# Subtracting the row maxima of attention scores on DVE instead of in a PE product

## The edit

The maxima are now kept as plain f32, and `shift` moves from PE's order to DVE's: DVE adds the negated maxima to the scores as it reads them from PSUM, and writes the result to halves of `up` and `vp`, which the rotation of the next item uses later. The exponential reads those SBUF tiles. PE may write new scores to a bank as soon as DVE has done its `shift`; before, it waited for the exponential. DVE's maxima no longer wait for the PE product of two groups before.

```diff
-        negmax = sb("negmax", [P, 2, WINDOWS], F32R)
+        negmax = sb("negmax", [P, 2, WINDOWS])
...
+        def less_max(u):
+            return (up, vp)[u // 2][:, u % 2].rearrange("p t n -> p (t n)")
...
             # ScalarE, exponentials(it, u)
-                nc.scalar.activation(prob[:, u % 2, :], p_score[:, u % 2, :], ACT.Exp, scale=QK_SCALE).then_inc(exped, 1)
+                nc.scalar.activation(prob[:, u % 2, :], less_max(u), ACT.Exp, scale=QK_SCALE).then_inc(exped, 1)
...
             # DVE, highest(it, u)
                 dve.wait_ge(scored, k + 1)
-                if k >= 2:
-                    dve.wait_ge(shifted, k - 1)
...
+            def shift(it, u):
+                k = QUADS * it + u
+                dve.wait_ge(maxed, k + 1)
+                nc.vector.tensor_tensor(out=less_max(u).rearrange("p (c k) -> p c k", k=KEYS),
+                                        in0=p_score[:, u % 2, :].rearrange("p (c k) -> p c k", k=KEYS),
+                                        in1=negmax[:, u % 2, :].unsqueeze(2).broadcast_to([P, WINDOWS, KEYS]),
+                                        op=ALU.add).then_inc(shifted, 1)
...
             # DVE's order in an item
                     highest(it, 0)
+                    shift(it, 0)
                 if feeds:
                     nc.vector.tensor_tensor(out=x1, in0=p_att, in1=x[:, s, :], op=ALU.add).then_inc(x1_set, 1)
...
                     highest(it, 1)
+                    shift(it, 1)
                     denominators(it, 0)
                     highest(it, 2)
+                    shift(it, 2)
                     denominators(it, 1)
...
                     highest(it, 3)
+                    shift(it, 3)
                     denominators(it, 2)
                     denominators(it, 3)
...
             # PE, scores(it, j)
                 if j >= 2:
-                    pe.wait_ge(exped, QUADS * it + j - 1)
+                    pe.wait_ge(shifted, QUADS * it + j - 1)
...
-            def shift(it, u):
-                pe.wait_ge(maxed, QUADS * it + u + 1)
-                nc.tensor.matmul(p_score[:, u % 2, :].rearrange("p (c k) -> p c k", k=KEYS), ident_r[:],
-                                 negmax[:, u % 2, :].unsqueeze(2).broadcast_to([P, WINDOWS, KEYS]),
-                                 start=False, stop=True, skip_group_check=True).then_inc(shifted, 1)
...
             # PE's order in an item: the four calls of shift are gone
-                    shift(it, 0)
...
-                    shift(it, 1)
                     scores(it, 2)
...
                     turn_probs(it, 0)
-                    shift(it, 2)
                     scores(it, 3)
...
                     turn_probs(it, 1)
-                    shift(it, 3)
...
             # PE, before the mixing
-                    pe.wait_ge(exped, QUADS * (it + 1))
+                    pe.wait_ge(shifted, QUADS * (it + 1))
```

More of the change, by code:

```diff
@@ L1684, in _ @@
                     nc.tensor.matmul(p_mean, mean_w[:], xs2[:], start=True, stop=True).then_inc(meaned, 1)
-                if attends:
-                    shift(it, 0)
                 if prepares_ffn(it):
```

## The computation

```python
# per layer; x is (sequence, 256, 128), 16 heads of 64, windows of 32 tokens
q = rotate(l2norm(x @ Wq) * q_scale)
k = rotate(l2norm(x @ Wk) * k_scale)
sim = einsum('bhwie,bhwje->bhwij', bq, bk2) * 8.0       # keys: own window and the one before
sim = where(mask, -max_float, sim)
attn = softmax(sim, -1)                                  # exp(sim - rowmax) / sum
x = einsum('bhwij,bhwje->bhwie', attn, bv2) @ Wo + x
x = (a * gelu(gate)) @ W2 + b2 + x                       # a, gate from layernorm(x) @ W1 + b1
```

## Baseline

| | before |
|---|---|
| median of 3 runs | 662.47 us (660.67 to 708.51) |
| profiled execution | 660.34 us |
| span of its slowest core | 658.5 us |
| PE busy | 596.8 us (91%) |
| DVE busy | 443.1 us (67%) |
| ACT busy | 373.5 us (57%) |
| POOL busy | 328.2 us (50%) |

### Its profile

How to read it: one execution, slowest core, us unless ns; L and a number is a source line. 1 busy time by engine, 2 the same in 40 slices (tenths; PEclk the granted TensorE clock), 3 DMA queues, 4 the chain that set the end, 5 groups by cost and what they waited for, 6 DMA issues and landing times. The chain is left out here.

```text
span 658.5 us, 13963 instructions; the slowest of 8 cores (647.0 to 658.5 us)
## 1 busy us (share of the span) xinstructions
PE 596.8 (91%) x5162; PEld 461.1 (70%) x5162; DVE 443.1 (67%) x904; ACT 373.5 (57%) x730; POOL 328.2 (50%) x314
## 2 busy tenths in 40 slices
PE   7999998947789998999999999899998999989885
PEld 5766675736468786787867788587876878778663
DVE  4577746537538696776868778696885869768512
ACT  3576757524336663756647575565746667464512
POOL 2450000007428874578836778277763887447200
PEclk8799999978779999999999999999999999999968
DMA  8200000001432214231161302613035220302100
GB/s 209 76 1 2 2 1 1 2 0 33 135 126 68 62 34 134 128 98 33 48 230 36 110 1 78 218 37 93 3 97 196 65 67 24 106 1 77 53 0 17
DMA packets 32771, 44.48 MB, mean 68 GB/s; under 512 B 5312, under 2 KB 31680, under 8 KB 31936
## 3 DMA queue, kind: packets, MB, share of 16 engines
q1 hardware_dynamic: 32704, 43.59, 22.0%
HBM read 18.14 MB, written 0.26 MB: 28 GB/s over the span
## 5 line engine op out<-in xcount | busy, mean ns | idle before, releaser
L1149 POOL TENSOR_TENSOR f_sqs<-f_sq 128x256 f32<-128x256 f32 x96 | 78.3, 818 | 162.9 <-ACT f_sq L1229 161.4
L1159 POOL TENSOR_TENSOR f_rot<-f_up,f_vp 128x512 f32<-128x512 f32 x96 | 129.7, 1360 | 20.6 <-DVE f_laid_k L1394 19.1
L1648 PE MATMUL f_plast<-f_y_t,t_w_vo 128*128 128x256 f32 x384 | 92.8, 387 | 0.6 <-ACT f_y_t L1277 0.6
L1166 POOL TENSOR_TENSOR f_prob<-f_prob,f_rden 128x512 f32<-128x512 f32 x48 | 52.6, 1097 | 78.3 <-DVE f_rden L1416 78.1
L1383 DVE TENSOR_TENSOR f_up<-f_pqk,t_straight 128x512 f32<-128x512 f32 x96 | 65.7, 685 | 37.6 <-ACT f_sq L1229 25.0
L1648 PEld LDWEIGHTS f_plast<-f_y_t,t_w_vo 128*128 128x128 f32 x384 | 74.6, 195 | 12.0 <-ACT f_y_t L1277 1.4
L1229 ACT ACTIVATE f_sq<-f_pqk 128x512 f32<-128x512 f32 x96 | 57.2, 596 | 42.2 <-PE f_pqk L1537 41.0
L1535 PE MATMUL f_pqk<-f_xs_hi,t_wqk_hi 128*128 128x256 f32 x192 | 65.6, 342 | 0.0
L1384 DVE TENSOR_TENSOR f_vp<-f_pqk,t_crossed 128x512 f32<-128x512 f32 x96 | 65.1, 678 | 0.0
L1549 PE MATMUL f_plast<-f_sqs,t_head_ones 128*128 128x256 f32 x192 | 58.8, 398 | 4.8 <-POOL f_sqs L1149 4.8
L1630 PE MATMUL f_pscore<-f_prob_t,t_xw 64*128 64x256 f32 x384 | 57.1, 417 | 3.4 <-DVE f_y_t L1423 2.7
(11 more groups left out here) (177 smaller groups left out, 1246.1 us busy)
## 6 DMA issues: line engine op xcount, KB each, us to landing
t_raw<-w_layers SPq DMA_DIRECT2D x6, 2632.0 KB, 9.9
t_k_pairs<-f_laid_k SPq DMA_DIRECT2D x192, 64.0 KB, 2.0
t_q_pairs<-f_laid_q SPq DMA_DIRECT2D x96, 128.0 KB, 2.1
a_w<-w_attn SPq DMA_DIRECT2D x1, 576.0 KB, 6.1
t_trig<-consts SPq DMA_DIRECT2D x1, 512.0 KB, 6.2
a_x<-x SPq DMA_DIRECT2D x2, 128.0 KB, 3.7
out<-stream SPq DMA_DIRECT2D x1, 256.0 KB, 2.3
a_w<-w_attn SPq DMA_DIRECT2D x1, 196.0 KB, 4.1
```

The costliest lines, as they stand in the source:

```text
L1149: nc.gpsimd.tensor_tensor(out=sqs[:, m % 2], in0=sq[:, m % 2, 0], in1=sq[:, m % 2, 1], op=ALU.add)\
L1159: nc.gpsimd.tensor_tensor(out=rot[:, k % 3], in0=up[:, m % 2], in1=vp[:, m % 2, ::-1, :], op=ALU.add).then_inc(rotated, 1)
L1648: last = nc.tensor.matmul(p_att, w_vo[:, layer_of(it) % 2, head, :], y_t[:, head, :], start=(head == 0), stop=(head == HEADS - 1))
```

## On the chip

New time over old: 1.0061, so slower.

| | before | changed |
|---|---|---|
| median | 660.53 us (20 runs) | 664.46 us (20 runs) |
| ratio, 95% interval | | 1.0061, 1.0034 to 1.0089 |
| span of the slowest core, profiled | 658.5 us | 657.9 us |
| PE busy | 596.8 us | 588.2 us |
| DVE busy | 443.1 us | 471.5 us |

The change costs about 4 us, clear of its interval and far under 2%. The interval, and the times of cores over many runs further down, leave out the runs that the chip disturbed, while the medians in this table are of all runs. The slowest spans of the two profiles say little, because the cores of one profile differ by up to 12 us from each other; the medians of the cores in the last row say 2 to 4 us.

The account below looks back on a forecast made before the run. PE was taken as nearly full outside attention, so the change acts through the attention relay's gaps: 0.7 us later less 0.4 us back, net 0.3 us an item, 12 x 0.3 = 4 us, giving 666 us, range 657 to 675 us.

Parts of the forecast that it names:

- delayed sums on DVE: Attention stage: DVE's sums stand behind the added subtractions, making each item 0.7 us later before 0.4 us comes back.
- the relay from maximum to transpose is longer, 0.7 us an item later and 0.4 us back: Attention stage, per item: 0.7 us later through delayed sums, 0.4 us back from PE's shorter order, net 0.3 us.
- the sum of group 0 moves by up to 1.4 us: DVE's order: group 0's sum stands behind two subtractions; it and its normalisation move up to 1.4 us, part of it slack.
- the 0.4 us forecast for later groups: Relay of the groups after group 0: they move by about 0.4 us, partly hidden by ScalarE's order.
- the exponential comes some 0.2 us later: Relay on ScalarE: a DVE pass of about 0.69 us replaces a PE step of 0.48 us, delaying the exponential some 0.2 us.
- PE's removed work, 12 us, will mostly not be gained: PE's order: 48 removed products free 12 us, but much is lost to waits for the paired queries' DMA and GpSimd.
- The rival, 654 us, from slack in DMA and GpSimd: If DMA and GpSimd leave slack in most items, two thirds of PE's 12 us return: 654 us; no chance of its own given.

## Review

### Why the prediction was right, and where its reasons were not

The kernel took 664.46 us, 1.0061 times the kernel before (1.0034 to 1.0089). The forecast was 666 us, from a net loss of 4 us that was put down to delayed sums on DVE. The size came out right, but by luck: the relay that was to cost 4 us cost next to nothing, and a cost that the prediction did not name, TensorE's clock, was of about the same size. The range of 657 to 675 us would have held no loss at all as well.

An item is one layer of one sequence, twelve in all (0 to 11), with four groups of heads (0 to 3); the relay of a group goes from scores and row maximum on DVE through the exponential, DVE's sum and GpSimd's normalisation to PE's transpose.

**The main cause is TensorE's clock.** With the products of the maxima taken out of its stream, PE has less to do between waits that stay. Its idle time in the attention stages, over the twelve items, grew from 23.0 to 23.3 us, in three profiles of the kernel before, to 33.0 and 33.7 us in two of the changed kernel, by about as much as the work taken out. In the eight cores the granted clock fell to 1.2 GHz behind item 1 twice in each profile of the kernel before, and 21 and 17 times in those of the changed kernel. Over the ten intervals between the mixings (the products of probabilities and values) of items 1 to 11 this took 0.7 to 0.8 us a core before, and 4.3 and 3.1 us after: a loss of 2.3 to 3.6 us, out of 2.4 to 4.8 us by which the mean span between the mixings of items 0 and 11 grew (433.6, 433.2 and 434.1 us to 438.0 and 436.5 us). The same intervals without a fall of the clock add up to 390.7 to 391.4 us before and 391.5 and 391.2 us after. Many runs say the same: by the mean granted clock of every core, the cores of the kernel before spent 45.6 us of a run at 1.2 GHz (27 runs) and those of the changed kernel 56.0 us (23 runs), an estimate from the two levels. Within either kernel 1 us more at 1.2 GHz goes with about 0.4 us more span, so 10.4 us are worth 4.2 us; the mean span of a core grew by 4.0 to 4.3 us.

**Step: the relay from maximum to transpose is longer, 0.7 us an item later and 0.4 us back.** The sum took half of a 1.4 us delay as the loss of each item, with no row for the half, and it wrote 12 x 0.3 as 4 where it is 3.6. This step failed as the source of the loss: in the intervals without a fall of the clock the net is 0.1 us or less on average (single intervals moved between 0.9 us shorter and 0.5 us longer), where 0.3 was forecast. Both parts exist. With the passes on DVE added alone, and PE's product kept, the ten intervals without a fall are 3.8 us longer in all and the kernel takes 1.0084 times as long; with the product left out and nothing added, they are 2.0 us shorter. Added up these are 1.8 us longer, and the changed kernel has 0.4 us. The rest may come from scores that are released by the subtraction and not by the exponential; no run separates that.

**Step: the sum of group 0 moves by up to 1.4 us.** It moved the normalisation of group 0 by 0.9 us in the even items and the last (3.4 to 4.3 us after the first maximum; by 1.3 us in item 4) and not at all in the other odd ones, where GpSimd is busy until 4.3 us either way. The scores of group 3 start 5.9 to 7.0 us after the first maximum in the items with an FFN beside, before and after (5.0 in item 4 before alone). In the kernel before 55 of these 88 starts waited for the paired queries, in the changed kernel 39 and 30; the others followed the work ahead of them without a gap. That the delay would be partly slack was right; by the intervals without a fall it was nearly all slack. The normalisation of group 1 moved by 0.3 us in item 1, that of group 2 there by 0.2 us, near the 0.4 us forecast for later groups; in item 4 group 1 moved by 0.9 us. With the sum of group 0 put ahead of the subtraction of group 1 the kernel still took 1.0052 times as long.

**Step: the exponential comes some 0.2 us later.** That of group 1 does, by 0.2 to 0.35 us (0.8 in item 4). That of group 0 comes 0.25 us earlier (1.45 us after the maximum, 1.70 in the kernel before; only in item 4 is it later). PE's product used to queue there: in the kernel before the first maximum of the item at 255.34 us ended at 256.03, and the product started at 256.42, behind a product of the means that ran from 256.07.

**Step: PE's removed work, 12 us, will mostly not be gained.** Right: PE's busy time fell by 8.6 us, some of its products being slower at 1.2 GHz, and with the product left out alone the time was 1.0001 of the kernel before. But the prediction had the work vanish into waits at no price. The price was the clock: with the product left out alone, the intervals without a fall were 2.0 us shorter, and the clock took 2.2 us more, with 13 falls in place of 2.

**The rival, 654 us, from slack in DMA and GpSimd** did not happen: PE waits for the paired queries 10.9 us on the slowest core, before 8.9, and for GpSimd 21.8 us, before 10.1.

How far this is shown: filling one gap of the changed kernel with products that nobody reads brought PE's idle time from 33 to 25 us and the falls from 17 to 10, and over 11 runs the time at 1.2 GHz from 56.0 to 51.5 us a core. That the idle time lowers the clock rests on this and on the kernel with the product left out. But the time did not clearly follow: the ratios are 1.0064 without the filling and 1.0035 with it, their intervals overlap (1.0032 to 1.0095, and 1.0006 to 1.0063), the medians of the runs behind them are 662.46 and 662.17 us, and the mean span of a core is 0.5 us shorter, as the intervals without a fall grew by 1.1 us. Filling four gaps brought the falls to 4, but the time rose to 1.0108, since three of the products stood in front of the mixing, where PE had no idle time, and pushed it by 0.7 us an item. A kernel that has the change and keeps the clock at no cost was not made, so what the clock costs is read from the intervals and from the spans of cores, and no run gave it back. The total of idle time does not fix the count of falls: at 24.9 us, with the DVE passes added, the clock fell 12 times, and at 17.4 us, with four gaps filled, 4 times, where the kernel before has 2 at 23. Where the gaps lie counts too, and that stays open.

The Trainium skill, in TensorE: Matmul & The Clock Gate, "A second HAM failure mode: psum-queue depth-cycling", tells of another kernel, in which PE idled briefly between groups of matmuls, often enough for its clock to swing between the two rates. The trace here agrees: gaps of 1.76 and 0.48 us in item 6 of the changed kernel, after which 32 score products took 1.94 us in place of 1.08.

### What to carry to other kernels

Taking work off the busiest engine gains little where its next instruction waits for a DMA or another engine, and on TensorE it can cost, as here 2.2 us of clock for a product left out: before removing a product, see what fills its place, and compare the granted clock of that stage, on all cores, before and after. When two kernels differ by half a per cent, split the intervals between two fixed points of the code into those with a fall of the clock and those without; the medians of the two parts tell relay from clock where the slowest core's span tells nothing. Then check the split on many runs, by the mean granted clock and the span of every core.

### What the runs showed that was not expected

- The clock fell behind gaps as short as 1.76 and 0.48 us with one transpose group between them (core 5), and in one profile it fell on all eight cores in the same item, in the other on seven. Each fall lasted 3.4 or 6.8 us in items 1 to 11 and cost 1 to 2 us: in item 6 the stage took 16.25 us in the median of the first profile of the changed kernel, and 14.5 us in that of the kernel before.
- The granted clock was 1.00 or 0.50 of 2.4 GHz in every record of these profiles, and nothing between, with eight cores at work.
- The exponential of 128x512 takes 0.63 us from SBUF and 0.60 us from PSUM (631 and 633 ns against 600 ns in the groups), so 48 of them cost ScalarE 1.5 us more.
- Cores that run the same program differed by 16.3 us in one profile of the kernel before (646.3 us at a mean clock of 0.973, 662.6 us at 0.954).
